# Windows of the second branch overlapped: layer norm and inner layer of one beside the projections of the next, square roots on VectorE

### Which function is being tuned?

```python
def reference(...):
    x = inputs_q                       # (1, 4096, 256)
    xn = layernorm(x)
    return x + attn(xn) + ffn(xn)

def attn(x):                           # 16 heads of 16
    q, k, v = (yat_dense(x, w, b, a) for each)     # dot^2 / (dist + eps) + b, scaled
    sq = (q @ k^T) ** 2
    w = softmax(sq / (|q|^2 + |k|^2 - 2 sq + eps))
    return (w @ v) @ wo + bo

def ffn(x):                            # 2 layers, 8 heads of 64, window 128, inner width 682
    for l in range(2):
        h = shift_token(x)             # the second half of the columns moved down one row
        q, k, v = split(h @ wqkv[l])
        q, k = l2norm(q) * q_scale[l], l2norm(k) * k_scale[l]
        q, k = rotary_xpos(q, k)
        o = local_attention(8 * q, k, v)           # each window sees itself and the one before
        x = x + o @ wo[l]
        h = layer_norm(shift_token(x)) * ln_g[l] + ln_b[l]
        a, g = split(h @ w1[l] + b1[l])
        x = x + (a * gelu(g)) @ w2[l] + b2[l]
    return x
```

### What does the change do?

Each engine's generator becomes one loop over `periods()`: 65 periods of 64 slots, and a table says in which slot each piece runs. In period p window i = p goes through projections, rotation, local attention and its sum x1 (slots 0 to 62), and window j = p - 1 through layer norm and inner layer (slots 2 to 28). All projections and the transposes of queries and keys use bank 0, the layer norm and most of the inner layer bank 1. Three things move with it. The inverse square roots of both norms run on VectorE (`newton`, 10 operations each), with the rotation of the queries moved from VectorE to GpSimd and the normalised rows `hn` written by ScalarE. The row shift becomes a product with a shifted identity on TensorE, left in PSUM. The four exponentials of half the heads are spread over two slots. Smaller edits: weights are loaded in three groups, b2 is a row of w2, GELU writes into `hh`, keys and masks of two windows lie side by side so that a head needs one product for both. After the last step of the loop each engine runs out what is left of its generator.

```diff
+def newton(dve, out, half, tmp, sem, base):
+
+    dve.wait_ge(sem, base)
+    dve.tensor_scalar(out.bitcast(I32), half.bitcast(I32), -0.5, float(0x5F3759DF - (1 << 22) - (1 << 30)),
+                      ALU.mult, ALU.add).then_inc(sem, 1)
+    for k in range(3):
+        at = base + 1 + 3 * k
+        dve.wait_ge(sem, at)
+        dve.tensor_tensor(tmp, out, half, ALU.mult).then_inc(sem, 1)
+        dve.wait_ge(sem, at + 1)
+        dve.tensor_tensor(tmp, tmp, out, ALU.mult).then_inc(sem, 1)
+        dve.wait_ge(sem, at + 2)
+        dve.scalar_tensor_tensor(out=out, in0=tmp, scalar=1.5, in1=out, op0=ALU.add, op1=ALU.mult).then_inc(sem, 1)
 
 
...
+PE_X_TURN, PE_K_DOT, PE_Q_DOT, PE_V_DOT, PE_Q_TURN, PE_K_TURN = 0, 4, 6, 8, 20, 24
+PE_SIMS, PE_S_TURN, PE_PV, PE_O_TURN, PE_WO, PE_SHIFT = (28, 36), (42, 46), (50, 52), 56, 58, 62
+PE_H_TURN, PE_GATES, PE_EARLY, PE_LATE, PE_DOWN = 5, (8, 10), (12, 13), (16, 18), (21, 22)
+ACT_XT, ACT_K, ACT_Q, ACT_V, ACT_QT, ACT_KT = 1, 5, 7, 9, 21, 25
+ACT_EXPS, ACT_ST, ACT_OT, ACT_NORM, ACT_HT, ACT_GELU = ((32, 33), (40, 41)), (43, 47), 57, 3, 6, 14
+DVE_SSQ, DVE_TOPS, DVE_SUMS, DVE_SCALE, DVE_X1 = 12, (32, 40), 45, 56, 62
+DVE_STATS, DVE_GATE_EARLY, DVE_GATE_LATE, DVE_X2 = 2, 20, 21, 26
+POOL_SEAM, POOL_ROPE, POOL_Q, POOL_K = 0, 4, (13, 14, 15), (17, 18, 19, 20)
+SP_LOAD, SP_QKV, SP_WO, SP_MLP, SP_STORE = 0, 14, 60, 26, 28
 
...
+def periods():
+
+    for i in range(NWIN + 1):
+        for slot in range(SLOTS):
+            yield slot, i if i < NWIN else None, i - 1 if i else None
 
...
+    def project(i, part):
+
+        for c in range(DC):
+            src = xT[i % 2][:, 0, 1:P + 1] if c == 0 else xT[i % 2][:, 1, 0:P]
+            mm = pe.matmul(ps[0][:, :], src, wqkv[:, c, part * INNER:(part + 1) * INNER],
+                           start=(c == 0), stop=(c == DC - 1))
+        return mm
+
...
+    def q_turn(i):
+        pe.wait_ge(s["v_copied"], i + 1)
...
+            pe.wait_ge(s["gated"], NFC * (i - 1) + NFC - PER)
+        pe.wait_ge(s["q_rot"], i + 1)
+        turn(0)
...
-        sp.dma_start(f["hs"][1:P, :], f["x1"][b][0:P - 1, D // 2:D]).then_inc(s["shift"], 16)
...
+    def shift(i):
+
+        w = window(i)[1]
+        pe.wait_ge(s["x1"], i + 1)
+        mm = pe.matmul(ps[1][:, 0:P], f["down1"][:, :], f["x1"][i % 2][:, P:D], start=True, stop=(w == 0))
...
+            mm = pe.matmul(ps[1][:, 0:P], f["corner"][:, :], f["x1"][(i + 1) % 2][:, P:D], start=False, stop=True)
+        mm.then_inc(s["shifted"], 1)
...
-        pe.matmul(ps[1][:, 0:D], ones[0:1, :], f["b2"][0:1, :], start=False, stop=True).then_inc(s["down"], 1)
...
+    def exponentials(i, hp, e):
+        cols = keys(window(i)[1], i % 2)
+        act.wait_ge(s["neg_top"], 2 * i + hp // 2 + 1)
+        if hp == 0 and e == 0 and i:
+            act.wait_ge(s["rs_inv"], i)
+            act.wait_ge(s["s_turned"], score_groups(i))
+        for c in range(2):
+            h = 2 * (hp + c) + e
+            act.activation(f["s"][:, h, cols], ps[e][:, c * 2 * WINDOW + cols.start:c * 2 * WINDOW + cols.stop],
+                           ACT.Exp, bias=f["ntop"][:, h:h + 1], scale=f["rinv"][:, h:h + 1],
+                           accum_out=f["rs"][:, h:h + 1]).then_inc(s["exps"], 1)
...
+    def norm(j):
+        act.wait_ge(s["ln_mean"], j + 1)
+        if j:
+            act.wait_ge(s["h_turned"], j)
+        act.activation(f["hn"][:, 0:P], f["x1"][j % 2][:, 0:P], ACT.Identity, bias=f["lm"][:, :], scale=f["lr"][:, :])
+        act.activation(f["hn"][:, P:D], ps[1][:, 0:P], ACT.Identity, bias=f["lm"][:, :],
+                       scale=f["lr"][:, :]).then_inc(s["normed"], 1)
...
-        dve.tensor_tensor(tq[:, :, 0:hf], q3[:, :, hf:FD], sinq[:, :, 0:hf], ALU.mult)
-        dve.tensor_tensor(tq[:, :, hf:FD], q3[:, :, 0:hf], sinq[:, :, hf:FD], ALU.mult).then_inc(s["q_swapped"], 1)
-        yield
-        dve.wait_ge(s["q_swapped"], i + 1)
-        dve.tensor_tensor(q3, q3, cosq, ALU.mult).then_inc(s["q_straight"], 1)
-        dve.wait_ge(s["q_straight"], i + 1)
-        dve.tensor_tensor(qk[:, 0, :], qk[:, 0, :], tmp[:, 0, :], ALU.add).then_inc(s["q_rot"], 1)
-        yield from rest(9)
...
+    def squares(i):
+
...
+        dve.wait_ge(s["sq_sums"], 2 * i + 1)
+        dve.tensor_scalar(f["ssq"][:, :], f["ssq"][:, :], 1e-24, -0.5, ALU.max, ALU.mult).then_inc(s["sq_sums"], 1)
+        dve.wait_ge(s["sq_sums"], 2 * i + 2)
+        if i:
+            dve.wait_ge(s["exps"], FH * i)
+            dve.wait_ge(s["k_scaled"], i)
+        newton(dve, f["rinv"][:, :], f["ssq"][:, :], f["rtmp"][:, :], s["rinv"], NEWTON_OPS * i)
...
+    def stats(j):
...
+        dve.bn_stats(f["st"][:, 0, :], f["x1"][j % 2][:, 0:P])
+        dve.bn_stats(f["st"][:, 1, :], ps[1][:, 0:P]).then_inc(s["ln_stats"], 1)
...
+        newton(dve, f["lr"][:, :], f["mv"][:, 1:2], f["lt"][:, :], s["ln_rstd"], ROOT_OPS * j + 1)
+        dve.wait_ge(s["ln_rstd"], ROOT_OPS * (j + 1))
+        dve.scalar_tensor_tensor(out=f["lm"][:, :], in0=f["mv"][:, 0:1], scalar=-1.0, in1=f["lr"][:, :],
+                                 op0=ALU.mult, op1=ALU.mult).then_inc(s["ln_mean"], 1)
...
-        rsqrt_rounds(pool, rinv[:, :], f["ssq"][:, :], f["rtmp"][:, :], s["rinv"], RSQRT_OPS * i, range(1, 3))
-        pool.wait_ge(s["rinv"], RSQRT_OPS * (i + 1))
-        if i:
-            pool.wait_ge(s["exps"], FH * i)
...
+    def rotate_q(i, step):
+        if step == 0:
+            pool.wait_ge(s["sq_sums"], 2 * i + 2)
+            pool.wait_ge(s["roped"], i + 1)
+            pool.tensor_tensor(tq[:, :, 0:hf], q3[:, :, hf:FD], sinq[:, :, 0:hf], ALU.mult)
+            pool.tensor_tensor(tq[:, :, hf:FD], q3[:, :, 0:hf], sinq[:, :, hf:FD], ALU.mult).then_inc(s["q_swapped"], 1)
+        if step == 1:
+            pool.wait_ge(s["q_swapped"], i + 1)
+            pool.tensor_tensor(q3, q3, cosq, ALU.mult).then_inc(s["q_straight"], 1)
+        if step == 2:
+            pool.wait_ge(s["q_straight"], i + 1)
+            pool.tensor_tensor(qk[:, 0, :], qk[:, 0, :], tmp[:, 0, :], ALU.add).then_inc(s["q_rot"], 1)
```

More of the change, by code:

```diff
@@ L593, in sp_attend @@
         next(ffn, None)
+    for _ in ffn:
+        pass
 def pe_attend(pe, const, t, s, ffn):
@@ L944, in load_window @@
         sp.dma_start(f["rope0"][b][:, :, :], dram["rope"][w * P:(w + 1) * P, :, :]).then_inc(s[f"x_in{b}"], 16)
-    load_weights(0)
     load_window(0)
[L948 to L955, removed]
-            load_window(i + 1)
-        yield from rest(43)
-        sp.wait_ge(s["x1"], i + 1)
-        if i:
-            sp.wait_ge(s["normed"], i)
-        sp.dma_start(f["hs"][1:P, :], f["x1"][b][0:P - 1, D // 2:D]).then_inc(s["shift"], 16)
[L962 to L966, removed]
+    load_qkv(0)
@@ new lines, in sp_ffn @@
+    load_wo(0)
+    load_mlp(0)
+    for slot, i, j in periods():
+        if slot == SP_LOAD and i is not None and i + 1 < NWIN:
+            load_window(i + 1)
+        if slot == SP_QKV and i is not None and i % T == T - 1 and i + 1 < NWIN:
+            sp.wait_ge(s["v_dot"], i + 1)
+            sp.wait_ge(s["roped"], i + 1)
+            load_qkv(window(i + 1)[0])
+        if slot == SP_WO and i is not None and i % T == T - 1 and i + 1 < NWIN:
+            sp.wait_ge(s["proj"], i + 1)
+            load_wo(window(i + 1)[0])
+        if slot == SP_MLP and j is not None and j % T == T - 1 and j + 1 < NWIN:
+            sp.wait_ge(s["down"], j + 1)
+            load_mlp(window(j + 1)[0])
+        if slot == SP_STORE and j is not None:
+            l, w = window(j)
+            sp.wait_ge(s["x2"], j + 1)
+            sp.dma_start(x_out[l][w * P:(w + 1) * P, :], f["x2"][j % 2][:, :]).then_inc(s[f"stored{j % 2}"], 16)
@@ new lines, in project, with k_dot @@
+    def project(i, part):
+        for c in range(DC):
+            src = xT[i % 2][:, 0, 1:P + 1] if c == 0 else xT[i % 2][:, 1, 0:P]
+            mm = pe.matmul(ps[0][:, :], src, wqkv[:, c, part * INNER:(part + 1) * INNER],
+                           start=(c == 0), stop=(c == DC - 1))
+        return mm
+    def k_dot(i):
+        l, w = window(i)
+        pe.wait_ge(s["xT"], i + 1)
+        pe.wait_ge(s["seam"], i + 1)
+        if w == 0:
+            pe.wait_ge(s["w_qkv"], QKV_LOADS * (l + 1))
+        project(i, 1).then_inc(s["k_dot"], 1)
@@ new lines, in q_dot, with v_dot, turn @@
+    def q_dot(i):
+        pe.wait_ge(s["qk_squared"], 2 * i + 1)
+        project(i, 0).then_inc(s["q_dot"], 1)
+    def v_dot(i):
+        pe.wait_ge(s["qk_squared"], 2 * i + 2)
+        project(i, 2).then_inc(s["v_dot"], 1)
+    def turn(part):
+        for c in range(FH // 2):
+            tr = pe.transpose(ps[0][:, c * P:(c + 1) * P], qk[:, part, c * P:(c + 1) * P], ident[:, :])
+        tr.then_inc(s["qk_turned"], 1)
+    def q_turn(i):
+        pe.wait_ge(s["v_copied"], i + 1)
+        if i:
+            pe.wait_ge(s["gated"], NFC * (i - 1) + NFC - PER)
+        pe.wait_ge(s["q_rot"], i + 1)
+        turn(0)
@@ new lines, in k_turn, with sims @@
+    def k_turn(i):
```

(254 more changed lines are left out.)

456 lines of the change are left out of this document (135 added, 321 removed).

### What did one profiled run look like?

The page is one execution under the profiler, slowest core; times in us unless marked ns, Lnnn a source line. Parts: engine busy times, 40 slices in busy tenths (PEclk is TensorE's granted clock), DMA queues, the critical chain, the costliest instruction groups (busy, mean ns, idle before and its releaser), DMA issues.

```text
span 9236.8 us, 192003 instructions
## 1 busy us (share of the span) xinstructions
PE 7790.1 (84%) x71268; PEld 5079.6 (55%) x71268; DVE 7814.6 (85%) x12487; ACT 5996.0 (65%) x12536; POOL 7422.0 (80%) x6520
## 2 busy tenths in 40 slices
PE   5588888888888888888878888888888888888887
PEld 3255555555555555555555555555555555555555
DVE  7588888888888888888878888888888888888886
ACT  3366666666666666666656666666666666666665
POOL 4488888888888888888878888888888888888885
PEclk7699999999999999999999999999999999999999
DMA  3500000000000000000010000000000000000002
GB/s 92 160 12 7 15 5 15 7 7 14 7 15 6 15 7 5 15 7 15 6 33 7 5 15 7 13 7 8 13 7 15 5 15 8 7 14 7 8 5 79
DMA packets 321352, 164.93 MB, mean 18 GB/s; under 512 B 221582, under 2 KB 315300, under 8 KB 318372
## 3 DMA queue, kind: packets, MB, share of 16 engines
q1 hardware_dynamic: 320420, 152.65, 6.0%
HBM read 85.48 MB, written 62.91 MB: 16 GB/s over the span
## 4 chain that ended last, share of the span: by engine, by line
PE 55%; POOL 16%; ACT 14%; issue 7%; DMA 3%; DVE 3%; SPq 1%; ACTq 0%; POOLq 0%; DVEq 0%
PE rotating_ps L626 16%; PE rotating_ps L630 7%; PE out_ps L641 7%; PE rotating_ps L612 6%; ACT weights_T L690 4%; PE second_ps L977 4%; POOL pair L810 4%; ACT f_sim L1151 3%; DMA f_h_shift<-f_x 3%; POOL weights L806 3%; PE second_ps L1065 3%; PE second_ps L989 3%; ACT weights L678 2%; PE second_ps L1104 2%; POOL quad L812 2%
## 5 line engine op out<-in xcount | busy, mean ns | idle before, releaser
L690 ACT ACTIVATE weights_T<-rotating_ps 128x512 f32<-128x512 f32 x4096 | 2468.4, 603 | 2790.3 <-PE rotating_ps L630 2759.4
L678 ACT ACTIVATE weights<-rotating_ps,score_unit 128x512 f32<-128x512 f32 x4096 | 2841.6, 694 | 43.5 <-PE rotating_ps L612 43.5
L806 POOL TENSOR_SCALAR weights<-weights 128x2048 f32<-128x2048 f32 x1024 | 1972.5, 1926 | 1010.8 <-ACT weights L678 523.4
L626 PE MATMUL rotating_ps<-ident,weights 128*128 128x128 f32 x16384 | 2665.8, 287 | 128.1 <-ACT weights_T L690 106.5
L810 POOL TENSOR_TENSOR pair<-weights 128x1024 f32<-128x1024 f32 x1024 | 2443.8, 2387 | 85.4
L626 PEld LDWEIGHTS rotating_ps<-ident,weights 128*128 128x128 f32 x16384 | 1937.3, 146 | 790.2 <-ACT weights_T L690 289.1
L725 DVE RECIPROCAL inverse_ps<-oct 128x256 f32<-128x256 f32 x1024 | 1801.7, 1759 | 151.4 <-POOL oct L816 66.3
L752 DVE CUSTOM_DVE_ANT_1 weights<-weights,inverse_ps,row_top 128x1024 f32<-128x1024 f32 x1536 | 1900.3, 1237 | 16.2 <-issue 0.3
L612 PE MATMUL rotating_ps<-k_stack,q_stack 128*128 128x512 bf16 x4096 | 1604.2, 392 | 27.2 <-DMA q_stack<-scratch_qstack 24.3
L630 PE MATMUL rotating_ps<-top_row,minus_ones 128*128 128x512 bf16 x4096 | 1593.4, 389 | 0.0
L742 DVE TENSOR_TENSOR inverse_ps<-inverse_ps,pair 128x512 f32<-128x512 f32 x2048 | 1425.4, 696 | 121.6 <-DVE row_top L752 3.3
(11 more groups left out here) (203 smaller groups left out, 8110.9 us busy)
## 6 DMA issues: line engine op xcount, KB each, us to landing
scratch_qstack<-part SPq DMA_DIRECT2D x128, 128.0 KB
scratch_kstack<-part SPq DMA_DIRECT2D x128, 128.0 KB
k_stack<-scratch_kstack SPq DMA_DIRECT2D x16, 1024.0 KB, 5.3
q_stack<-scratch_qstack SPq DMA_DIRECT2D x512, 32.0 KB, 1.8
scratch_values<-values SPq DMA_DIRECT2D x16, 512.0 KB, 7.4
head_values<-scratch_values SPq DMA_DIRECT2D x16, 512.0 KB, 6.3
f_rope_in<-in_rope SPq DMA_DIRECT2D x64, 128.0 KB, 2.2
x_tiles<-in_x SPq DMA_DIRECT2D x8, 512.0 KB, 7.5
```

Of the source, the lines that this page charges most:

```text
L626: pe.matmul(out[:, j * P:(j + 1) * P], w[n % NW][:, c * P:(c + 1) * P], const["ident"][:, :], start=(j == 0), stop=False, is_transpose=Tru ...
L678: act.activation(w[n % NW][:, j * G:(j + 1) * G], bank(("S", 8 * n + j))[:, :], ACT.Square, scale=keep["unit"][:, tile, h:h + 1]).then_inc ...
L690: act.activation(pt[m % NPT][:, :], bank(("T", m))[:, :], ACT.Exp).then_inc(s["emptied"], 1)
L806: pool.tensor_scalar(d, d, -1.5 * SHRINK, POLE * SHRINK, ALU.mult, ALU.add).then_inc(s["denoms"], 1)
```

### How long did it take before?

| | |
|---|---|
| time, median of 3 runs | 9253.29 us |
| profiled execution, time | 9238.5 us |
| its span | 9236.8 us |
| TensorE busy | 7790.1 us (84%) |
| VectorE busy | 7814.6 us (85%) |
| GpSimd busy | 7422.0 us (80%) |
| ScalarE busy | 5996.0 us (65%) |
| mean granted clock of TensorE | 0.938 |

### What was expected?

VectorE, near 119 us busy plus about 6 us of gaps, was to bound each window, expected at 127 us. 9253 - 567 - 25 + 15 = 8676 us; predicted 8680 us, 8 chances in 10 between 8480 and 8980 us.

### Faster or slower?

Faster: a run takes 2.7% less time than it did.

The changed kernel takes 9008.52 us (median of 4 runs, 9004.21 to 9011.81) against 9258.57 us before on the same chip: a ratio of 0.973, 95% interval 0.9711 to 0.9749. The profiled execution spans 9002.5 us.

The account below looks back on a forecast made before the run.

Parts of the forecast that it names:

- the 127 us forecast: Time of one window in the loop: expected 127 us, where it filled about 136 us before.
- the floor: In the loop, VectorE near 119 us busy plus about 6 us of gaps: near 125 us per window.
- the 9 us per window forecast: Gain expected in the loop for each of 63 windows, 567 us in all.
- the term for the small operations: On VectorE per window: some 22 operations at about 0.2 to 0.7 us replace the query rotation; busy stays near 118 us.
- The other side: VectorE's small operations each wait 1.5 us for GpSimd: about 145 us per window, total near 9800 us; slower had chance 0.07.
- the two single terms: Wait for weights between the layers goes, 25.3 us once; last window's inner layer behind the loop costs about 15 us.

### Why the prediction missed its range

**The main cause.** The changed kernel is faster, but the move of the inverse square roots to VectorE took back about two thirds of what the rest of the change gives (464.2 of 728.0 us). The 1280 Newton operations take 843.0 us of VectorE's time, 659 ns each, because 658 of them stood until a running GpSimd instruction ended: each of these began beside one and ended 3 to 38 ns after it, and the other 622 took 153 to 194 ns. With the temporaries and arguments of the same operations in PSUM, and the norm of queries and keys one slot earlier, they took 217.8 us, 170 ns each, and the kernel 8507.01 us instead of 9008.52 us. With the roots put back on GpSimd it took 8544.35 us. The Trainium skill, page "SBUF — State Buffer", section "Who interferes with whom", says that a VectorE instruction with two SBUF inputs contends with a GpSimd instruction that reads SBUF, and that the loser is blocked in full. The trace agrees: an operation on 16 columns that takes 174 ns at its fastest lasts 1.13 us beside a GpSimd instruction and ends 0.03 us after it, and the same Newton operation with at most one SBUF input never took more than 183 ns. Outside the Newton chain one operation with a single SBUF input was held up as well: the one that halves the sums of squares, written back to SBUF, took 1096 ns on average, and 178 ns with its output in PSUM.

**Right: faster, and why.** The prediction held that each engine lost some 18 us per window (21 to 23 on GpSimd, by its own rows) in places where the serial chain was too tight, and that the new slots open them. The waits of TensorE for the rotated keys (410.9 us in all), of VectorE for the squares (238.4 us) and for the shift by DMA (143.1 us) are gone. With all of the change but the roots, which were put back on GpSimd, the kernel took 8544.35 us, and 64 steps took 125.2 us instead of 136.1 us. That this lies near the 127 us forecast is partly luck: VectorE is busy only 110.8 us there, so the floor from which the forecast came does not hold in that kernel. In the changed kernel the gain stayed small: TensorE's idle time per 64 steps fell from 18.9 to 15.3 us, where about 9 were forecast.

**Wrong: the size of the term for the small operations.** The prediction gave VectorE some 22 small operations per window at 0.2 to 0.7 us, set against the rotation of the queries that leaves it, and so kept its busy time near 118 us. The two were never added up. The rotation and the normalised rows took 6.0 us per window in the kernel before (383.3 us in all), so 22 operations cancel them only at 0.27 us each. The twenty Newton operations measured 0.66 us on average, with groups from 0.15 to 0.97 us: 13.2 us per window. Scaled from stretches of 400 us, VectorE is busy 125.4 us per 64 steps (379.2 of 400, times 132.3) instead of 117.6 us (345.6 of 400, times 136.1). Of the 9 us per window forecast, 3.8 us came.

**Wrong: the floor drawn from it.** VectorE near 119 us and 6 us of gaps gave 125 us, and 127 us was expected. At 125.4 us busy, with gaps of 6.9 us, VectorE fills the measured 132.3 us entirely. The form of the sum was right; its largest entry was not. With the operands of the Newton operations in PSUM the entry was about what the prediction took it for: VectorE was busy 117.2 us per 64 steps, the gaps were 7.2 us, and 64 steps took 124.4 us. And at 0.7 us for each of the 22 operations, the top of its own price, the prediction's sum would have given 133.0 us (117.6 + 15.4 - 6.0 + 6), close to the 132.3 us measured.

**The other side was named, and was half of the answer.** The sentence on the strongest way to a slower kernel described this very wait, at 1.5 us for each of 21 operations. What was measured is about 0.49 us of waiting per operation (659 less 170 ns): a third of that. It should have been part of the likeliest case, since a row of the kernel before already showed 759 ns for an operation on 16 columns (the one with a single SBUF input), and the 2.27 us add beside it.

**Right in sign, small: the two single terms.** GpSimd's wait for weights between the layers, 25.3 us once, is gone. The part behind the loop grew by 8.0 us, where 15 us were forecast.

**What of the account stays open.** With the temporaries in PSUM the Newton operations fall by 625.2 us and the one that halves the sums of squares by 58.7 us, while two small operations that still read two SBUF operands grow from 104.8 to 256.7 us. Net that is 532.0 us against 501.5 us of time. The norm also starts one slot earlier there; what this slot is worth alone was not tried.

### What carries over to other kernels?

A chain of small dependent operations has no fixed price: beside a GpSimd that is busy 81% of the time, a VectorE operation with two SBUF inputs can last until the running GpSimd instruction ends (up to 2.2 us here), and the profile counts it as busy, not as waiting. Look for means far above minima, and for ends that fall on another engine's ends. Where the chain must stay on VectorE, put its temporaries in PSUM, in a part of a bank that is free at that time, as was done here; else leave it on GpSimd, if that has room, as here (89% busy, and 464 us faster than with the chain on VectorE).

### What did the runs show that was not expected?

- A chain of small operations waits again and again because GpSimd starts its next instruction in the gap: in the changed kernel a Newton operation ran from 4057.29 to 4057.46 us, GpSimd started its next instruction at 4057.30 us, and the Newton operation that began at 4057.49 us lasted 1.14 us. Ten operations of one norm took from 4052.33 to 4058.63 us.
- Taking the waits out of one group moves some to the next: with the Newton operands in PSUM, the operation behind the layer norm's chain, which still reads two SBUF tiles, rose from 288 to 1661 ns, and the one on four columns from 675 to 1175 ns.
- TensorE's granted clock differed between the kernels, as a share of full speed, which is the upper of its two levels, 2.4 GHz. In the stretch from 3000 to 3400 us it was 0.99 with the Newton operands in PSUM (TensorE busy 364.63 us) and 0.92 with the roots on VectorE in the old layout (329.88 us busy). Between these two the order does not hold: 0.95 in the changed kernel (353.26 us busy), 0.96 in the kernel before (344.50 us busy). Over the whole execution the same 70400 matmuls kept TensorE busy 7797.4 us in the changed kernel, at a mean of 0.938, and 7614.2 us with the operands in PSUM, at 0.961. How much of the 501.5 us between these kernels comes by way of the clock is not shown. The stretch in the kernel with the operands in PSUM, with the roots on VectorE in the old layout, and in the changed kernel:

```profile
3000.00:3400.00 400.00, 364.63 (x3509) 241.00 (x3509) 376.92 (x650) 298.77 (x628) 353.56 (x241) 0.99 0.02 7
```

```profile
3000.00:3400.00 400.00, 329.88 (x2998) 213.71 (x2994) 347.10 (x583) 251.00 (x526) 295.19 (x200) 0.92 0.04 11
```

```profile
3000.00:3400.00 400.00, 353.26 (x3273) 233.76 (x3273) 379.33 (x614) 280.64 (x584) 332.83 (x227) 0.95 0.04 11
```
